# A group-norm and 3x3 convolution kernel on one core: fine halves of late weights finished by accumulating DMA, sums written back onto x, the first unit reordered, two engines' loops written out

### Which function is being tuned?

```python
# x: (32, 256, 64, 64) float32; weight: (256, 256, 3, 3) float32
def _gn(v, G=32, eps=1e-5):
    g = v.reshape(B_, G, C_ // G, H_, W_)
    m = jnp.mean(g, axis=(2, 3, 4), keepdims=True)
    s = jnp.var(g, axis=(2, 3, 4), keepdims=True)
    return ((g - m) / jnp.sqrt(s + eps)).reshape(v.shape)

def reference(x, weight):
    # a 3x3 convolution with a border of one zero, computed there by FFT
    return x + _L0_conv_ref(_gn(x), weight)
```

### Which lines change?

The fine halves of eight of the ten weight sets are no longer subtracted by VectorE: ScalarE writes the negative of the set in float16 (`minus_weights`) and a DMA on GpSimd's queue adds the float32 set. (So six such DMAs stand among the first items.) Factors of the sets move into `unsc`, which has seven entries. ScalarE scales half of the raw weights, the transposes are ordered by chunk over eight PSUM banks, and `centre(0)` stands ahead of the mixing. `add_up` writes its copy onto x itself and not into `extra`, which drops its waits for `x_done`. The first unit has a program of its own on ScalarE (`unit_first`). The subtraction of the planar end rows is two instructions. The image loops of VectorE and ScalarE are written out; those of TensorE and SyncE stay.

```diff
-        unsc = sb("unsc", [P, 4, CH], f32)
+        unsc = sb("unsc", [P, 7, CH], f32)
+
+
+        UNSC = (-4.0, 4.0, 1.0, 2.0, -2.0, 6.0, -6.0)
+        FROM_A, MINUS_A, FROM_B, TWICE_B, MINUS_TWICE_B, FROM_E, MINUS_E = range(7)
...
-        mix = [wbuf[:, 0:UCOL], wbuf[:, UCOL:2 * UCOL]] + [
-            u[:, :, :, :].rearrange("p l k n -> p (l k n)").bitcast(f32)[:, 0:UCOL] for u in (ue_hi, ue_lo)]
+        mix = [wbuf[:, 0:UCOL], wbuf[:, UCOL:2 * UCOL]]
+        even = ue_hi[:, :, :, :].rearrange("p l k n -> p (l k n)").bitcast(f32)[:, 0:UCOL]
+        fours = [v_lo[:, E0:E5 + 1, :].rearrange("p k n -> p (k n)").bitcast(f32)[:, 0:UCOL], wT[1]]
         tmix = wbuf[:, 0:4 * TAP].rearrange("p (l k n) -> p l k n", l=2, k=2)
-
-        prod = ctx.enter_context(nc.psum_tensor("prod", [P, 6, NPIX], f32))
+        middle = wbuf[:, 2 * UCOL:2 * UCOL + 2 * TAP].rearrange("p (l n) -> p l n", l=2)
+
+        prod = ctx.enter_context(nc.psum_tensor("prod", [P, 8, NPIX], f32))
...
-                    sp.wait_ge(u_ready, N_U)
+                    for l in range(2):
+                        sp.wait_ge(inner_added[l], 16)
...
-            for n in range(1, 8 * IMAGES):
+            def add_weights(n, dst, src, done):
+                pool.wait_ge(u_minus, n)
+                pool.dma_start(dst, src, accum_op=ALU.add).then_inc(done, 16)
+
+            def add_item(n):
                 pool.wait_ge(nhi_ready, n)
                 pool.dma_start(v_lo[:, item_kind(n), :], item[:, n % 2, :],
                                accum_op=ALU.add).then_inc(lo_added[item_kind(n)], 16)
 
+            for k in range(2):
+                add_weights(k + 1, u_lo[:, 2 + k, :], fours[k], u_added[k])
+            for l in range(2):
+                add_weights(3 + l, ue_lo[:, l, 0:2, :],
+                            wT[2 * l].rearrange("p (b n) -> p b n", b=KW)[:, 0:3:2, :], outer_added[l])
+            add_item(1)
+            add_item(2)
+            for l in range(2):
+                add_weights(5 + l, ue_lo[:, l, 2:4, :], tmix[:, l], inner_added[l])
...
-            def add_up(i, par, h, c, ends=0):
+            def add_up(i, par, h, c):
 
                 before = 2 * c + h if isinstance(i, int) and i == 0 else 4 * i + 2 * h + c
-                wait_all(act, (x_loaded[h][c], 16 * (i + 1)), (squares_ready, CH * i),
-                         (sums_ready, before), (x_done, ends))
-                nc.scalar.activation(extra[:, :, :].rearrange("p j n -> p (j n)").bitcast(f16),
-                                     xbuf[:, par, h, c, :], ACT.Copy,
+                wait_all(act, (x_loaded[h][c], 16 * (i + 1)), (squares_ready, CH * i), (sums_ready, before))
+                nc.scalar.activation(xbuf[:, par, h, c, :], xbuf[:, par, h, c, :], ACT.Copy,
                                      accum_out=sums[:, CH * h + c:CH * h + c + 1]).then_inc(sums_ready, 1)
...
+            def unit_first():
+
+                norm_edges(0, 1)
+                norm_rows(0, 0, 1, 0)
+
+                act.wait_ge(outer_added[1], 16)
+                act.wait_ge(tmixed, 2)
+                copy_first(0, A, 0)
+                norm_rows(0, 0, 1, 1)
+
+                act.wait_ge(u_added[0], 16)
+                minus_high(0, E0)
+                act.wait_ge(outer_added[0], 16)
+                act.wait_ge(tmixed, 1)
+                high(0, E0)
+                for l in range(2):
+                    act.wait_ge(tmixed, l + 1)
+                    high_weights(ue_hi[:, l, 2:4, :], tmix[:, l], 1.0)
+                    minus_weights(ue_lo[:, l, 2:4, :], tmix[:, l])
+                copy_first(0, A, 1)
+                minus_high(0, E5)
+                high(0, E5)
+                add_up(1, 1, 0, 0)
+                copy_first(0, B, 0)
+                minus_high(1, A)
+                copy_first(0, B, 1)
+                keep_inner(0, 0)
+                high(1, A)
+                keep_inner(0, 1)
+                add_up(1, 1, 0, 1)
+                add_up(1, 1, 1, 0)
+                add_up(1, 1, 1, 1)
+                minus_high(1, B)
+                high(1, B)
+                square_up(1, 1, 0)
+                square_up(1, 1, 1)
+
             def image(i, par, last=False):
-                unit(i, par, 0, last)
+                if isinstance(i, int) and i == 0:
+                    unit_first()
+                else:
+                    unit(i, par, 0, last)
                 unit(i, par, 1, last)
+
+            def minus_weights(dst, src):
+                nc.scalar.activation(dst, src, ACT.Copy, scale=-1.0).then_inc(u_minus, 1)
...
+            act.wait_ge(wrec_ready, 1)
+            nc.scalar.activation(wraw[0], wraw[0], ACT.Copy, scale=wrec[:, 0:1]).then_inc(w_scaled_act, 1)
             for c in range(CH):
                 for h in range(2):
                     add_up(0, 0, h, c)
...
-            high_weights(u_hi[:, 3, :], mix[2], 1.0 / 24)
-
-            act.wait_ge(u_ready, 4)
-            for l, (w, f) in enumerate(((wT[0], 0.25), (wT[2], 1.0))):
-                high_weights(ue_hi[:, l, 0, :], w[:, 0:TAP], f)
-                high_weights(ue_hi[:, l, 1, :], w[:, 2 * TAP:3 * TAP], -f)
+            high_weights(u_hi[:, 3, :], fours[1], 1.0)
+            for k in range(2):
+                minus_weights(u_lo[:, 2 + k, :], fours[k])
+            outer_taps = [wT[2 * l].rearrange("p (b n) -> p b n", b=KW)[:, 0:3:2, :] for l in range(2)]
+            for l in range(2):
+                high_weights(ue_hi[:, l, 0:2, :], outer_taps[l], 1.0)
+                minus_weights(ue_lo[:, l, 0:2, :], outer_taps[l])
+            for l in range(2):
+                nc.scalar.activation(middle[:, l, :], wT[2 * l][:, TAP:2 * TAP], ACT.Copy,
+                                     scale=0.5).then_inc(middle_ready, 1)
             minus_high(0, B)
             high(0, B)
-            for l, f in enumerate((0.25, 1.0)):
-                act.wait_ge(tmixed, l + 1)
-                high_weights(ue_hi[:, l, 2:4, :], tmix[:, l], 0.5 * f)
-            normalise(0, 0, 1)
-
-            act.wait_ge(u_ready, N_U)
             image(0, 0)
-            with act.Fori(0, IMAGES // 2 - 1) as two:
-                image(2 * two + 1, 1)
-                image(2 * two + 2, 0)
+            for i in range(1, LAST):
+                image(i, i % 2)
...
-                if first_unit and c == 0:
-                    pe.wait_ge(u_ready, 2 * k + 2)
+                if first_unit and c == 0 and k == A:
+                    pe.wait_ge(u_ready, 2)
+                if first_unit and c == 0 and k == B:
+                    for n in range(2):
+                        pe.wait_ge(u_added[n], 16)
...
+                            if first_unit:
+                                pe.wait_ge(outer_added[l], 16)
+                                pe.wait_ge(inner_added[l], 16)
...
+            pe.wait_ge(w_scaled_act, 1)
+            for tap in range(8):
+                turn(tap, 0)
+            pe.wait_ge(w_scaled, 1)
+            for tap in range(8):
+                turn(tap, 1).then_inc(w_turned, 1)
+            pe.wait_ge(wt_ready, 1)
+            turn(8, 0)
+            turn(8, 1).then_inc(w_turned, 1)
...
-                nc.vector.tensor_tensor(planar, left, right, ALU.subtract)
+                nc.vector.tensor_tensor(planar[:, 0], left[:, 0], right[:, 0], ALU.subtract)
+                nc.vector.tensor_tensor(planar[:, 1], right[:, 1], left[:, 1], ALU.subtract)
...
+                m, w, r = wmax[:, c:c + 1], wpow[:, c:c + 1], wrec[:, c:c + 1]
                 dve.wait_ge(w_loaded[c], 16)
-                nc.vector.tensor_reduce(wmax[:, c:c + 1], wraw[c], AX.X, ALU.max,
-                                        apply_absolute_value=True).then_inc(wscale_step, 1)
-            dve.wait_ge(wscale_step, 3)
-            nc.vector.tensor_tensor(wpow[:, :].bitcast(i32), wmax[:, :].bitcast(i32), expmask[:, :],
-                                    ALU.bitwise_and).then_inc(wscale_step, 1)
-            dve.wait_ge(wscale_step, 4)
-            nc.vector.tensor_scalar(wmax[:, :], wpow[:, :], 2.0 ** -100, None,
-                                    ALU.max).then_inc(wscale_step, 1)
-            dve.wait_ge(wscale_step, 5)
-            nc.vector.reciprocal(wrec[:, :], wmax[:, :]).then_inc(wscale_step, 1)
-            for n, sign in enumerate((1.0, 2.0, -1.0, -2.0)):
-                nc.vector.tensor_scalar(unsc[:, n, :], wmax[:, :], sign / (TAP_SCALE * ROW_SCALE), None,
+                nc.vector.tensor_reduce(m, wraw[c], AX.X, ALU.max, apply_absolute_value=True).then_inc(wscale_step, 1)
+                dve.wait_ge(wscale_step, 4 * c + 2)
+                nc.vector.tensor_tensor(w.bitcast(i32), m.bitcast(i32), expmask[:, c:c + 1],
+                                        ALU.bitwise_and).then_inc(wscale_step, 1)
+                dve.wait_ge(wscale_step, 4 * c + 3)
+                nc.vector.tensor_scalar(m, w, 2.0 ** -100, None, ALU.max).then_inc(wscale_step, 1)
+                dve.wait_ge(wscale_step, 4 * c + 4)
```

(125 more changed lines are left out.)

4 lines of the change are left out of this document (1 added, 3 removed).

### What did one profiled run look like?

How to read it: one execution, slowest core, us unless ns; L and a number is a source line. 1 busy time by engine, 2 the same in 40 slices (tenths; PEclk the granted TensorE clock), 3 DMA queues, 4 the chain that set the end, 5 groups by cost and what they waited for, 6 DMA issues and landing times.

```text
span 2731.2 us, 40887 instructions
## 1 busy us (share of the span) xinstructions
PE 2677.9 (98%) x15396; PEld 1510.8 (55%) x15396; DVE 2557.0 (94%) x2613; ACT 2125.5 (78%) x1868; POOL 220.6 (8%) x266
## 2 busy tenths in 40 slices
PE   3999999999999999999999999999999999999999
PEld 2555555555555555555555555555555555555555
DVE  8999999999999999999999999999999999999997
ACT  5887788787877878787787787878778787887773
POOL 0000000000000000000000000000000000000000
PEclk8999999999999999999999999999999999999999
DMA  3675665765756756656667567566566566575653
GB/s 135 143 175 122 161 167 122 173 158 127 177 141 143 174 114 170 170 117 170 157 130 175 141 143 173 135 150 172 120 165 170 118 173 157 127 177 129 156 115 94
DMA packets 73963, 405.36 MB, mean 148 GB/s; under 512 B 8208, under 2 KB 8208, under 8 KB 40848
## 3 DMA queue, kind: packets, MB, share of 16 engines
q0 software_dynamic: 36720, 133.71, 36.8%
q1 hardware_dynamic: 37152, 270.81, 26.2%
HBM read 136.58 MB, written 134.22 MB: 99 GB/s over the span
## 4 chain that ended last, share of the span: by engine, by line
DVE 45%; PE 19%; issue 18%; ACT 10%; DMA 7%; DVEq 1%; ACTq 0%; SPq 0%
PE prod L412 14%; DVE diff L598 8%; DMA v_lo<-item 7%; PE prod L425 5%; DVE xbuf L649 4%; ACT xn L249 4%; DVE diff L612 3%; DVE sumdiff L630 3%; DVE item L551 3%; DVE sumdiff L631 3%; ACT v_lo L266 3%; DVE xbuf L664 3%; DVE item L555 2%; DVE first L657 2%; DVE item L605 2%
## 5 line engine op out<-in xcount | busy, mean ns | idle before, releaser
L412 PE MATMUL prod<-v_hi,u_hi 128*128 128x504 f16 (+1 forms) x3072 | 1168.2, 380 | 27.6 <-DVE v_lo L583 24.1
L412 PE MATMUL prod<-v_lo,u_hi 128*128 128x504 f16 (+1 forms) x3072 | 1168.1, 380 | 0.0
L412 PE MATMUL prod<-v_hi,u_lo 128*128 128x504 f16 (+1 forms) x3072 | 1167.9, 380 | 0.0
L266 ACT ACTIVATE v_lo<-item 128x2048 f16<-128x2048 f32 x255 | 486.7, 1909 | 311.8 <-DVE item L558 158.5
L425 PE MATMUL prod<-v_hi,ue_hi 128*128 128x256 f16 x2048 | 559.2, 273 | 4.8 <-DVE sumdiff L631 2.5
L425 PE MATMUL prod<-v_lo,ue_hi 128*128 128x256 f16 x2048 | 559.1, 273 | 0.0
L425 PE MATMUL prod<-v_hi,ue_lo 128*128 128x256 f16 x2048 | 559.0, 273 | 0.0
L412 PEld LDWEIGHTS prod<-v_hi,u_hi 128*128 128x128 f16 x3072 | 301.0, 98 | 385.8 <-issue 25.9
L412 PEld LDWEIGHTS prod<-v_hi,u_lo 128*128 128x128 f16 x3072 | 301.1, 98 | 364.3 <-issue 2.2
L412 PEld LDWEIGHTS prod<-v_lo,u_hi 128*128 128x128 f16 x3072 | 301.0, 98 | 357.0 <-issue 1.4
L270 ACT ACTIVATE v_hi<-item 128x2048 f16<-128x2048 f32 x255 | 483.6, 1897 | 0.0
(11 more groups left out here) (104 smaller groups left out, 2322.8 us busy)
## 6 DMA issues: line engine op xcount, KB each, us to landing
xbuf<-in_x_dram SPq DMA_DIRECT2D x128, 1024.0 KB, 6.4
out_dram<-xbuf SPq DMA_DIRECT2D x128, 1024.0 KB, 4.2
v_lo<-item POOLq DMA_DIRECT2D x255, 512.0 KB, 5.8
xbuf<-in_L_conv_weight_dram SPq DMA_DIRECT2D x1, 1152.0 KB, 5.2
item<-in_L_conv_weight_dram SPq DMA_DIRECT2D x1, 1152.0 KB, 7.6
```

Of the source, the lines that this page charges most:

```text
L266: nc.scalar.activation(v_lo[:, k, :], item[:, k % 2, :], ACT.Copy, scale=-1.0).then_inc(nhi_ready, 1)
L412: ins = nc.tensor.matmul(bank[:, :, o0:o1], w[:, 2 * k + b, col:col + P], v[:, ci, :, b, o0 + kw - 1:o1 + kw - 1], start=(n == 0), stop=(n ...
```

### What were the times without the change?

| what | value |
|---|---|
| median of 3 | 2731.23 us |
| profiled execution, its own time / its span | 2733.03 us / 2731.2 us |
| granted TensorE clock, mean over the span | 0.993 |
| TensorE matmul (PE) busy | 2677.9 us (98%), 15396 instructions |
| VectorE (DVE) busy | 2557.0 us (94%), 2613 instructions |
| ScalarE (ACT) busy | 2125.5 us (78%), 1868 instructions |
| instruction-fetch queues (q14, q8) | 91 packets, 0.84 MB |

### What did the forecast say?

TensorE was taken to bound the kernel from about 102 us. The first unit ending some 6 us earlier, less 1 us for unit 1, gave net 5 to 6 us: 2725.5 us, between 2718 and 2733.

### What happened to the run time?

Change in run time: -0.19%.

The changed kernel takes 2726.35 us (median of 21 runs, 2725.61 to 2727.71) against 2731.57 us before on the same chip (21 runs, 2730.22 to 2733.08): 5.2 us less, a ratio of 0.9981 with a 95% interval of 0.9975 to 0.9988. The profiled execution took 2725.61 us. Its span is 2723.8 us, 7.4 us under the 2731.2 us before; that pair differs by more than the medians because the profiled execution before was one of the longer ones (2733.03 us) and the one after the shortest. So 2.2 us of the 7.4 are the choice of executions, and no row says in which stretch they lie.

A forecast was written before the change was run, and what follows sets the result against it.

The forecast's parts named there:

- The start of unit 0: First matmul's wait on VectorE's chain: mean ahead of a mix and earlier transposes take 2 us off 24.1 us.
- The wait for pair B's DMA: First unit, TensorE's 3.5 us DMA wait: about 1 us kept as gain, with four weight DMAs queued ahead.
- The end of unit 0: TensorE's waits of 2.5 and 1.9 us there shrink by about 3 us, as VectorE reaches its gathers sooner.
- The giveback in unit 1: ScalarE's late sums and squares of image 1 hold back unit 1's copies by 3 to 4 us; 1 us taken off.
- can gain nothing there: From about 102 us TensorE is always busy, so in-place sums, split subtraction and written-out loops gain nothing.
- The forecast's 2790 us: Other side: fetching written-out programs stalls VectorE 1 us beyond its slack in each of 62 units; chance of slower 0.14.

### Why the prediction held, and where its steps failed

The forecast was 2725.5 us, between 2718 and 2733; the kernel takes 2726.35, 5.2 us less than before. The size and the main place were right, and unit 1 was rightly expected to give a part back. One step failed outright, and terms of the sum missed in ways that cancelled: the first unit was to end 6 us sooner and ended 8.9 us sooner, and 1 us was to be given back where 3.25 us were. That the net of the two, 5.65 us, fits the 5 to 6 us forecast is in part luck. The gain is 0.19%, just short of the more than 0.2% that was held most likely.

**The main cause of the outcome** is the first unit. By the two traces TensorE reaches unit 1 at 93.01 us in place of 101.91, 8.9 us sooner, and gives 3.25 us back in unit 1: 5.65 us of the 7.4 us between the spans. The other 1.8 us come from the loops, in the steady units. Both parts of the work on the first unit are needed. With ScalarE's old order in it the kernel took 2728.16 us, with the fine halves of pair B's and the outer sets back on VectorE 2728.75 us: 1.8 and 2.4 us worse than the whole change.

**The start of unit 0**: 2 us were forecast, from the mean moved ahead of a mix and earlier transposes; 3.0 us came (45.86 to 42.83). No run undid this part, so which of its edits gives them isn't shown.

**The wait for pair B's DMA**, the one that adds pair B's rows to `v_lo`: forecast as 1 us shorter; it is 0.4 us longer, 3.82 us against 3.46. The step named the four weight DMAs ahead in the queue but priced them too low. The DMA goes out 3.1 us sooner than with those sets subtracted on VectorE, and lands no sooner, 9.1 us behind its issue in place of 6.0. VectorE's saving of two subtractions ahead of pair B's rows, 3.34 us, was wholly lost there; the sets moved to DMA pay only later in the unit, where unit 1 starts 2.9 us sooner for them (95.88 against 93.01).

**The end of unit 0**: both waits were to shrink by about 3 us in all; they are gone, 4.4 us. Another 1.8 us is TensorE's pace: without its waits unit 0 takes 48.2 us before and 46.4 us after, where a unit at full clock takes 41.60. The granted clock over the unit rose from 0.89 to 0.91 of 2.4 GHz: before, the profile's clock is 0.50, the 1.2 GHz level, from 96 to 99 us, right behind the two waits, and after it stays at 1.00 there. The forecast had no term for this, and that the change brings it about isn't shown: with nothing but the loops written out, the kernel before still ended unit 0 with waits of 1.4 and 1.9 us, the clock was 1.00 from 96 to 99 us, and the unit took 54.39 us in place of 56.05. So up to 1.7 us of the 8.9 can differ between executions of the same first unit.

**The giveback in unit 1**: the mechanism was right, ScalarE's sums and squares of image 1 come after unit 0 and hold back unit 1's copies, but its price of 1 us was too small. It measured 3.25 us. With one of the three late sums moved some 11 us earlier, into an idle stretch of ScalarE, unit 1 fell from 44.85 to 43.79 us and the kernel to 2724.62 us; with ScalarE's old order, which has all of them early, unit 1 took 42.32 us. The last 0.7 us over 41.60 isn't accounted for.

**The step that failed** is that the written-out loops "can gain nothing there", with code fetch as a risk for the written-out program only. It was the loops that had the trouble. With the loops alone written out, the kernel before took 2729.43 us against 2732.21, a gain of 2.8 us whose interval just reaches none (a ratio of 0.9980 to 1.0000). 1.8 us of it are plain in the traces: before, unit periods of 41.60 us have that much excess, in pieces too small for the page, and written out none. About 1 us more lies in the first two units, where the clock fell at another place. And kept in the changed kernel, the loops made it 2788.71 us, 57 us slower than the kernel before. (The forecast's 2790 us for a written-out program that stalls is close to this by chance: it was the looped one.) VectorE then waits twice at the top of each pass of four units, 3.3 us at the branch and 3.7 us seven entries behind it, and TensorE waits for its late gathers and ScalarE's copies, about 4 us a pass.

**Why the loops cost that** is where they stand in VectorE's program. Six 128x1 memsets ahead of the loop, with nothing else changed, made the kernel before take 2787.67 us in place of 2731.29; sixteen of them took the changed kernel with its loops from 2788.71 to 2726.31 us, the time of the written-out program. So in the changed kernel writing the loops out is worth nothing beyond taking them off a bad place. The split of the planar subtraction, made alone in the kernel before, cost it 44 us (2776.33 us); it adds four instructions ahead of the loop and eight to its body, and as the longer body ran without a wait behind sixteen memsets, the four ahead of it are what fits. Counted in the trace, the second wait sat on entry 191 of VectorE's program with the whole change in loops, with the split alone, with the loops kept but no split, and with the six memsets. If edges lie 256 entries apart, the next, entry 447, is again inside the loop, which ends at 462 to 476 there and in the kernel before. After the sixteen memsets the loop spans 200 to 492 and holds only the second of these edges. That kernel's instruction DMAs moved nothing between 630 and 730 us, a stretch in which the kernel before, the one with six memsets and the changed one with its loops kept moved four packets each (from the DMA view of the kernel before):

```profile
q14 instruction: 4, 0.03, 0.1%
```

The Trainium skill, in "Advanced Engine Details and Errata", section "ISA Cache", says that an engine other than TensorE holds 32 KB of its instructions in two lines of 16 KB, 256 instructions each. These runs agree: a body of 284 to 292 entries that touches three stretches of 256 fetches in every pass, and one that touches two doesn't fetch at all. What lies exactly in a line wasn't seen, the count of 191 is of trace entries, not of addresses, and no wait marks entry 447, so the second edge is inferred.

**Not isolated**: the sums written back onto x. No run undid them alone. In the steady units they leave no gain to see: TensorE's period there was 41.60 us before, but for the 1.8 us that went with the loops alone, and is 41.60 us after.

### What carries over to other kernels?

Before a looped engine program is blamed or praised for its instructions, look at the rows at the top of a pass for waits on issue, and shift the loop by a few cheap instructions: here 6 cost 56 us and 16 gave 62 us back. Work moved from a busy engine to a DMA queue also moves ahead of whatever that queue carries next; compare issue to landing, not only the engine's time. Where the first unit's order is changed, look at the unit after it for what was put off.

### What did the runs show that was not expected?

A wait for code at a loop's branch costs VectorE about 3.35 us, and where the edge of the next block of code (VectorE's entry 191) follows within 7 to 11 entries, the instruction behind that edge starts 5.0 to 5.3 us after the first one behind the branch; a stall of 3.4 us alone was within its slack of four units (0.1 us left a pass on TensorE), the two together, 7.1 us, cost TensorE about 4 us a pass. The price falls with the distance from the branch to that edge. Against the same kernel with its loops written out (2726.35 us for the changed one, 2729.43 us for the kernel before), it is 62 and 58 us at 7 entries behind the branch (2788.71 and 2787.67 us), 47 us at 9 entries (2776.33 us, the kernel before with the split), 4.6 us at 11 entries (2730.90 us, 1.44 us of wait left) and 2.8 us at 13 entries (2732.21 us, the kernel before, on the same chip as its written-out form). The two dearest have bodies of 292 and 284 entries.
